# Causal mask matmuls of one decoder layer: the second of each two cut from 128 to 64 columns

## The diff under test

The first mask matmul of each head keeps its 128 columns and the second has 64. In `scan` the half of rows 0 to 63 stays first, and the half of rows 64 to 127 writes only the last 64 columns of the block, as its mask is zero in the first 64. In `scores` the mask is transposed: the half of rows 64 to 127 now comes first, with 128 columns, and the half of rows 0 to 63 comes second and writes only the first 64. The number of matmuls, their weights, the score matmuls and the order of the steps stay.

```diff
-                    for half in range(2 if diag else 0):
+                    for half in (0, 1) if diag else ():
+                        skip = SIDE * half
                         for par in range(2):
                             side = slice(SIDE * par, SIDE * (par + 1))
-                            pe.matmul(scan_bank(r, par)[:, w - TOK:w], halves_sb[side, 0, half, :],
-                                      halves_sb[side, 1, half, :], start=(half == 0), stop=False, skip_group_check=True)
+                            pe.matmul(scan_bank(r, par)[:, w - TOK + skip:w], halves_sb[side, 0, half, :],
+                                      halves_sb[side, 1, half, skip:], start=(half == 0), stop=False,
+                                      skip_group_check=True)
...
-                        for half in range(2 if diag else 0):
+                        for half in (1, 0) if diag else ():
+                            n_cols = TOK if half else SIDE
                             for par in range(2):
                                 side = slice(SIDE * par, SIDE * (par + 1))
-                                pe.matmul(bank[:, BANK[name, m + par, 0], col:col + TOK],
-                                          halves_sb[side, 0, half, :], halves_sb[side, 2, half, :],
-                                          start=(half == 0), stop=False, skip_group_check=True)
+                                pe.matmul(bank[:, BANK[name, m + par, 0], col:col + n_cols],
+                                          halves_sb[side, 0, half, :], halves_sb[side, 2, half, 0:n_cols],
+                                          start=(half == 1), stop=False, skip_group_check=True)
```

## What the kernel has to compute

```python
attn = jnp.einsum('bhqd,bhkd->bhqk', q, k) / math.sqrt(HEAD_DIM)
attn = attn + alibi_bias(seq_len, N_HEADS)[None] + causal_mask(seq_len)[None, None]   # -inf where j > i
attn = jax.nn.softmax(attn, axis=-1)
y = jnp.einsum('bhqk,bhkd->bhqd', attn, v)
...
x = x + ga * _L0_attn_ref(h, L0_attn_W_qkv, L0_attn_W_o)
h = _layernorm(x, axis=-1) * (1 + cb) + sb
x = x + gb * _L0_ffn_ref(h, ...)     # mixture of 8 small experts, two chosen, with LoRA
```

## The kernel as it stood

| what | value |
|---|---|
| median of 3 runs | 658.91 us (648.37, 658.91, 659.39) |
| the profiled execution's own time, and its span | 653.26 us, 651.5 us |
| TensorE matmul busy | 589.4 us (90%), 5424 matmuls |
| TensorE weight load busy | 288.8 us (44%) |
| VectorE, ScalarE, GpSimd busy | 441.5 us (68%), 358.3 us (55%), 54.9 us (8%) |
| mean granted TensorE clock | 0.944 of full speed |
| chain that ended last: PE, DVE, ACT | 61%, 13%, 3% |
| of it the lines of mix, scores, scan | L1116 18%, L1096 12%, L1069 9% |
| of it the masks of scores and of scan | L1091 3%, L1065 2% |

### One profiled run, no edit

How to read it: one execution, slowest core, us unless ns; L and a number is a source line. 1 busy time by engine, 2 the same in 40 slices (tenths; PEclk the granted TensorE clock), 3 DMA queues, 4 the chain that set the end, 5 groups by cost and what they waited for, 6 DMA issues and landing times.

```text
span 651.5 us, 13967 instructions
## 1 busy us (share of the span) xinstructions
PE 589.4 (90%) x5424; PEld 288.8 (44%) x5424; DVE 441.5 (68%) x756; ACT 358.3 (55%) x754; POOL 54.9 (8%) x85
## 2 busy tenths in 40 slices
PE   7786859988999998799999999999999999998977
PEld 4444535444445444344444444344444444443454
DVE  2573736878685778987887888777678877831145
ACT  1102323345544654366677677677767676767732
POOL 1000000301010101001001001001001010101042
PEclk7886759998999999799999999999999999998999
DMA  6726735333262611010010010010010000000010
GB/s 192 161 87 88 225 86 158 123 88 90 65 185 40 116 32 36 1 44 2 10 36 3 10 36 2 2 43 3 3 44 2 18 1 19 2 13 7 9 34 32
DMA packets 22911, 34.99 MB, mean 54 GB/s; under 512 B 3800, under 2 KB 10840, under 8 KB 22712
## 3 DMA queue, kind: packets, MB, share of 16 engines
q1 hardware_dynamic: 20940, 31.73, 18.3%
q10 hardware_dynamic: 1908, 2.38, 2.1%
HBM read 23.34 MB, written 11.80 MB: 54 GB/s over the span
## 4 chain that ended last, share of the span: by engine, by line
PE 61%; DVE 13%; ACT 3%; issue 2%; POOL 2%; DVEq 0%; ACTq 0%
PE bank L1116 18%; PE bank L1096 12%; PE bank L1069 9%; DVE part_max L878 8%; PE bank L1176 4%; PE bank L1194 4%; PE bank L1091 3%; ACT probs L754 2%; PE bank L1150 2%; PE bank L1065 2%; PE bank L1132 1%; PE bank L1166 1%; PE bank L1187 1%; PE bank L1040 1%; PE bank L1030 1%
## 5 line engine op out<-in xcount | busy, mean ns | idle before, releaser
L754 ACT ACTIVATE probs<-bank 128x512 f32<-128x512 f32 (+1 forms) x576 | 297.5, 573 | 155.4 <-PE bank L1096 145.8
L878 DVE TENSOR_REDUCE part_max<-bank 128x2 f32<-128x1024 f32 (+3 forms) x302 | 315.8, 1069 | 93.6 <-PE bank L1069 91.8
L1116 PE MATMUL bank<-probs,vt 128*17 128x256 f32 (+1 forms) x2432 | 177.6, 370 | 2.5 <-ACT yT_sb L777 2.4
L1096 PE MATMUL bank<-qaug,kaug 54*128 54x512 f32 (+3 forms) x640 | 147.8, 463 | 2.5 <-DVE part_max L878 1.4
L1069 PE MATMUL bank<-kaug,qaug 52*128 52x512 f32 (+3 forms) x640 | 134.3, 424 | 15.4 <-DMA qaug<-qk_parts 6.7
L1096 PEld LDWEIGHTS bank<-qaug,kaug 54*128 54x128 f32 x640 | 62.9, 191 | 70.9 <-issue 41.0
L1069 PEld LDWEIGHTS bank<-kaug,qaug 52*128 52x128 f32 x640 | 65.6, 195 | 29.5 <-issue 11.6
L1116 PEld LDWEIGHTS bank<-probs,vt 128*17 128x17 f32 x2432 | 42.5, 96 | 74.7 <-issue 52.5
L1091 PE MATMUL bank<-halves_sb 64*128 64x128 bf16 x512 | 38.3, 229 | 12.9 <-DMA qaug<-shift_rows 7.0
L1065 PE MATMUL bank<-halves_sb 64*128 64x128 bf16 x512 | 38.8, 230 | 10.3 <-DVE part_max L878 7.0
L1091 PEld LDWEIGHTS bank<-halves_sb 64*128 64x128 bf16 x512 | 15.5, 97 | 51.8 <-issue 23.9
(11 more groups left out here) (124 smaller groups left out, 426.8 us busy)
## 6 DMA issues: line engine op xcount, KB each, us to landing
qk_parts<-stage SPq DMA_DIRECT2D x16, 512.0 KB, 3.3
kaug<-qk_parts SPq DMA_DIRECT2D x42, 128.0 KB, 4.0
qaug<-qk_parts SPq DMA_DIRECT2D x72, 64.0 KB
work_sb<-x SPq DMA_DIRECT2D x14, 128.0 KB, 2.2
out<-work_sb SPq DMA_DIRECT2D x14, 128.0 KB, 1.8
xin<-x SPq DMA_DIRECT2D x3, 512.0 KB, 4.2
vt<-wmod SPq DMA_DIRECT2D x2, 512.0 KB, 4.3
wqkv_sb<-wqkv SPq DMA_DIRECT2D x1, 768.0 KB, 7.7
```

The source lines that it names most:

```text
L754: act.activation(probs[:, at + par, 0:w], bank[:, BANK["scores", m + par, 0], 0:w], ACT.Exp, scale=SCALE).then_inc(exp_done, 1)
L878: ins = dve.tensor_reduce(part_max[:, n % 2, :, SUBS * pr + s, c], bank[:, first:first + 2, 0:w], AX.X, ALU.max)
L1096: ins = pe.matmul(bank[:, BANK[name, m + par, 0], col:col + w], kaug[rows, 2 * g + pr, TOK * kb:TOK * (kb + 1)], qaug[rows, 2 * g + pr, TO ...
L1116: ins = pe.matmul(bank[32 * hh:32 * hh + VC, ACC, query:query + w], vt[:, kb, GROUP * g + hh, :], probs[:, GROUP * (chunk % RING_CHUNKS) + ...
```

## Forecast, written ahead of the run

TensorE was taken to bound the kernel through most of its span. Of 5.8 us saved in the mask groups, 4.4 us counted as on the path, taking 658.91 us to 654.5 us, with 8 chances in 10 for 645 to 660 us.

## Measured

The edit cost 0.85% of the run time.

Over 20 runs of each, side by side, the kernel takes 658.49 us (653.9 to 668.51) in place of 654.14 us (647.71 to 659.39): the ratio is 1.0085, with a 95% interval of 1.0051 to 1.012. The change made it slower by a little under one per cent. The profiled execution took 657.78 us, with a span of 656.0 us and a mean granted clock of 0.932, against 653.26 us, 651.5 us and 0.944 of before. Ratios with an interval in brackets leave out the slow runs, those more than 1.5% above the fastest of their kernel (here 5 of the 20 before and 1 of the 20 after); medians, clocks and whatever is called "of all runs" are over all. The means of all runs are 658.73 us and 654.12 us, a ratio of 1.0070 (95%: 1.0035 to 1.0105).

What follows compares the result with a forecast made beforehand.

Steps and rivals of the forecast that it cites:

- What bounds the kernel: Whole span: TensorE bounds most of it, busy 97.95 of 100 us late, but 36.79 of 47 us early.
- The sum: Mask groups: a quarter of 0.09 us saved in each of 256 groups, 5.8 us, about three quarters on the path, 4.4.
- The case that the forecast set aside in half a sentence: Second two masks of each group: if the weight loads, which stay, set their pace, the saving is nothing.
- The clock, the way to the other side: One late 100 us stretch: thinner stream lets clock fall to 0.79, kernel about 685 us; over 2% slower, chance 0.03.
- The base: Whole kernel before the change: 658.91 us, the time from which the forecast subtracted its gain.

## Afterwards

### Why the prediction was wrong

The main cause of the measured outcome is TensorE's granted clock: with the second masks at 64 columns the kernel spends 85.7 us at the lower of the two levels (1.2 GHz), the mean of 20 runs, where the kernel before spends 68.5 us (mean of 29). Over those 29 runs of the unchanged kernel, which differ among themselves by 18.7 us, a straight line gives 0.30 us of time for each us at the lower clock; so 17.2 us are 5.2 us, and 4.6 us were measured between the means of all 20 runs of each. A line through runs is not a cause by itself, but the traces go with it: matched matmul by matmul, the kernel after falls behind the one before where the clocks differ, by 4.5 us in all with 17.1 us more at the lower clock, and from the 2301st matmul (at 315 us) to the 5401st the lag moves by 0.02 us. At equal time at the lower clock, 75 us, the lines through the runs of both kernels give 655.9 us before and 655.4 us after: apart from the clock the change does next to nothing.

- **What bounds the kernel.** The forecast took TensorE as the bound late and VectorE's and other waits as a part of it early. Right, and it is the reason for both halves of the result: late, from 460 to 560 us, TensorE is 97.85 us of 100 busy and its clock stays at 1.00; early it has gaps, and its clock changes level. The forecast used this only to count early savings less.
- **The sum, which failed first.** It said that a group of four masks holds the stream for 0.09 us, that a quarter of the columns is a quarter of that, 0.0225 us, and that 256 groups give 5.8 us, 4.4 of them on the path. The distance of 0.09 us was right, its division by columns was wrong. It is made of two parts: 63 to 67 ns up to the second masks, and 28 ns from there to the scores. Only the first follows the columns of a mask, those of the first one. With the second masks at 192, 128, 64 and 16 columns the scores start 95 ns behind the group's first matmul each time, and what follows at 387 or 388 ns (medians over the groups at the full clock). With the first masks cut to 64 columns, the second start at 36 ns in place of 63 behind them, and the group is 27 ns shorter. At the lower clock it is the same: what follows starts at 623 to 625 ns with the second masks at 128, 64 and 16 columns, and at 570 ns with the first ones cut too. The change shortened the half of the group whose columns are hidden. The case that the forecast set aside in half a sentence, that nothing is saved, is the one that came; that weight loads hide the columns, as it put it there, was not tried apart. The trace is only consistent with it: the weight load of the score matmuls starts with the second masks and is recorded as 187 ns long at any width.
- **The Trainium skill on that term.** "TensorE: Matmul & The Clock Gate", in the section "Wait — 56ns, not 53.3ns?", gives back-to-back starts at the full clock as columns over 2.4 GHz plus some 2.5 ns, by which 64 columns fewer are an estimated 27 ns. The first masks agree in the difference (27 ns, from 63 to 36). The second masks don't (28 ns to the next matmul at 16 columns and at 192), and there the measurement decides.
- **The clock, the way to the other side.** It was named, with the mechanism that came: a thinner stream lets it fall. It was given one chance in 33 of 2% or more, and priced as a single long stretch in the late part, 685 us. That was the wrong place and the wrong size. The clock fell where it was already unsteady, in the first half, and in small pieces: in the two profiled executions once for 10.3 us before and twice for 23.9 us after, around 250 to 290 us, and those are where the 4.5 us of difference between them arise. In other executions the extra falls lie elsewhere in the first half (with the second masks at 16 columns 10.2 us there, as before, but 41.0 us for 24.7 between 80 and 230 us), so the place of each is not fixed. The forecast had no sentence for a loss below 2%, though the clock of the early stretch (0.79) stood among its rows. With only the groups after about 327 us narrowed, the time is that of before (1.0013, 0.9965 to 1.0061); with only those ahead of that narrowed, the whole loss is there (1.008, 1.0019 to 1.014). With all columns back and only the order of the halves changed, it is gone (1.0026, 0.998 to 1.0071). With the second masks at 16 columns the loss is there again (1.0100 over all runs, 1.0059 to 1.0141, against 1.0070 for 64 columns), and that it is larger is not shown.
- **The Trainium skill on the clock.** The same page of the Trainium skill, in "Part 1: The HAM clock gate", has it that the lower level is the default and that activity releases it. The traces agree in direction: the records show 0.5 and 1 and nothing between, and the mean clock falls from 0.957 through 0.95, 0.935 and 0.930 as the second masks go from 192 over 128 and 64 to 16 columns (the last step is within its uncertainty).
- **The base.** 658.91 us was the median of three runs; with 20 it is 654.14. The forecast of 654.5 us was a gain against the first and is none against the second, and the measured 658.49 lies inside the range given while the kernel is slower. A range around three runs that differ by 11 us says little of a change of one per cent; most of that spread is the clock too (correlation of time and time at the lower clock 0.93).

Open: what exactly covers the second masks' columns, and what in a matmul the clock goes by; only the columns were varied here. The clocks of the kernel before stem from other runs than the 20 that its ratio is made of.

### What to carry to other kernels

Before pricing a matmul by its columns, look at the distance from its start to the next start in the timeline, and ask which of the two it belongs to: in a short sequence one instruction's columns can set the pace while another's are hidden entirely, and cutting the hidden ones is worth nothing. Where the granted clock changes level within a kernel and TensorE has gaps, hidden columns may not be free to remove: here they helped to hold the clock. Price such a change at its gain at the full clock plus what the profile's time at the lower clock costs for each us (here 0.30 us), and compare many runs, with each one's clock beside its time.

### What the runs showed of the hardware

- Mask columns whose removal brought nothing forward, at the full clock or at the lower one, still moved the clock: 64 columns fewer in 512 of 5424 matmuls took the mean granted clock from 0.9475 to 0.935.
- The clock can fall while TensorE is recorded as mostly busy: in the 10.2 us ahead of the fall at 249 us it was 8.74 us busy by the records, with 9.38 us of VectorE. By the same records 8.21 of 9.5 us, with 9.14 us of VectorE, were followed by 10.5 us more at the full clock in the kernel before, so these busy times do not tell when a fall comes.
- Second masks of 192 in place of 64 bfloat16 columns, in three groups of four, cost nothing at the full clock, with the float32 score matmuls behind them: 335.22 us against 335.16 us for the late part of the program.
